# Layer 1's probabilities turned in 32x32 squares on VectorE and placed by transfers, instead of by TensorE

## The chip, the cores and the metric

One NeuronCore of a Trainium2 chip runs the whole program. The metric is the time of one execution on the device in microseconds (us). A core has five engines, each with its own queue of instructions: TensorE (PE in the rows, its weight loads PEld), VectorE (DVE), ScalarE (ACT), GpSimd (POOL) and SyncE (SP), which here only issues transfers. The engines are ordered against each other by semaphores alone.

## The reference

Two layers, each attention followed by a feed-forward part, on x of 8 batches x 128 tokens x 512 features in float32. The change is in the attention of layer 1, which has 32 heads of 128:

```
h_q = (rmsnorm(layernorm(x)) @ w_q.T);  h_k = ctx @ w_k.T;  h_v = ctx @ w_v.T     # (b, 128, 32, 128)
score = einsum('bqhd,bkhd->bhqk', h_q, h_k) + position_bias[None]
score = softmax(where(mask, score, -inf));  score = where(mask, score, 0)
attn = einsum('bhqk,bkhd->bqhd', score, h_v).reshape(b, lq, 32 * 128)
out = hidden_states + attn @ w_out.T
```

The second product sums over the keys k. TensorE sums over the partitions of its operands, and the softmax leaves the probabilities with the queries on the partitions, so each 128x128 square (one batch of one head) has to be transposed before that product.

## The kernel before, in words

Layer 1 runs as 16 iterations of two heads each: the first one written out, 14 in a hardware loop, the last one written out. `Layer.steps(j, kind)` gives the order of the work of head j (0 or 1) in an iteration as a list of tokens; every engine walks the same list and does its own part of each token. All eight batches of a head are handled in two halves u of four batches (512 columns).

The tokens are: `K`, `Q` (projections of keys and queries, 12 matmuls of 512 columns each, one token for each half; inside an iteration they are those of the next head), `V` (four units of 24 matmuls of 256 columns, values of both heads), `S` (scores of a half, L1032), `M` (VectorE adds bias and mask and takes the row maximum, L1504 and L1509), `E` (ScalarE exponentials, L736), `N` (VectorE the inverse sums, L1516 and L1519; GpSimd the multiplication, L1830), `C` (GpSimd adds bias and mask for a coming head), `T` (the transposition of a half), `PV` (four units of two batches, L1074), `O` (the output projection, eight units of six matmuls of 512 columns), `I` (the splitting of a 512 KB weight item into a high and a low part on ScalarE and GpSimd).

A `T` token before the change: TensorE transposes four 128x128 squares into a PSUM bank (`turn_probs`, L1057) once GpSimd has normalised them, ScalarE copies the bank to `P1` (`turned_high`, L748), and `attend` (L1074) waits for that copy. There is one `P1` of 1024 columns for both heads.

The results of `K`, `Q`, `V`, `PV` and `O` go through a ring of four PSUM banks. TensorE may fill a bank again when VectorE (for `PV` first ScalarE, then VectorE) has emptied it; for `K`, `Q` and `V` that is one copy on VectorE (L1478). In an iteration of the loop the order was

```
j=0:  S00 V0 S01 V1 T00 V2 T01 V3 K10 K11 PV00 PV01 Q10 PV02 PV03 Q11
j=1:  S10 K'0 S11 K'1 T10 Q'0 T11 PV10 PV11 Q'1 PV12 PV13 O0 .. O7
```

with TensorE's tokens alone; a name such as T10 is head 1, half 0, and K' and Q' are those of head 0 of the next iteration. SyncE issues the weight items (L625) and the two bias tables (L617, L621), six transfers in an iteration, each behind waits for the buffer that it fills.

Of the kernel before, what the change touches and what calls it, by code (L numbers as in the profile page):

```python
# [135 lines left out]
class Layer:  # L136
# [35 lines left out]
    def steps(self, j, kind):  # L172
        last = kind == "last"
        k, q = [("K", j + 1, u) for u in range(2)], [("Q", j + 1, u) for u in range(2)]
        v = [("V", 0, n) for n in range(self.v_units)]
        s, m, e, n = ([[(kind, j, u)] for u in range(2)] for kind in "SMEN")
        t = [("T", j, u) for u in range(2)]
        pv = [[("PV", p, n) for n in range(4)] for p in range(2)]
        o = [[("O", p, b) for b in range(B)] for p in range(self.heads // 2)]
        item = {n: [] if last and n[0] != "O" else [("I", n, 0)] for n in self.items}  # L180
        c = [] if last and j == 1 else [("C", 1 - j, u) for u in range(2)]
        first, second = s[0] + m[0] + e[0] + n[0] + m[1], s[1] + e[1] + n[1] + c
        if kind == "first" and j == 0:
            return (first + k[:1] + second + k[1:] + t[:1] + q[:1] + t[1:] + item["QA"] + q[1:] + item["O0"] + pv[0])
        if last and j == 0:
            return (first + k[:1] + second + k[1:] + item["O0"] + t[:1] + q[:1] + t[1:] + q[1:])
# [90 lines left out]
def xattn_ffn_kernel(nc, x, ctx_t, stream, mask0, mask1, cos_sin, ident_in, position_bias, ln_weight, b12, b3,  # L277
                     tail_wvd, tail_auxv, tail_wvu, tail_keys, tail_wr, tail_logrel, tail_cols, tail_scalars, out):
    es = ExitStack()
    with es:  # L280
# [3 lines left out]
        def sem(name):  # L284
            return es.enter_context(nc.semaphore(name))
# [10 lines left out]
        P1 = sb("P1", [128, T])  # L296
        OT1 = [sb(f"OT1_{p}", [128, 2, T], F32R) for p in ("hi", "lo")]
        before_layer1_rest = sb("before_layer1_rest", [128, 3 * T])
# [90 lines left out]
        pt_ready = sem("pt_ready")  # L389
        v_turned = sem("v_turned")  # L390
# [208 lines left out]
        def _(sp):  # L599
# [6 lines left out]

            def layer_loads(layer):
                def body(i, last):
                    if layer is L0:
                        names = [t[1] for t in layer.tokens[layer.kind(i)] if t[0] == "I"]  # L610
                    else:
                        names = [n for n in layer.items if not last or n[0] == "O"]
                    for name in names:
                        if not layer.shared_kv and name == "QA":
# [68 lines left out]
        def _(act):  # L683
# [60 lines left out]
            def turned_high(layer, i, j, u):  # L744

                act.wait_ge(t_filled, layer.soft(i, j, u))
                if layer is L1:
                    act.activation(P1[:, u * HALF:(u + 1) * HALF], turned[u][:], ACT.Copy).then_inc(pt_ready, 1)  # L748
                    return
                act.activation(turned_to(j)[0][:, u, :], turned[u][:], ACT.Copy).then_inc(pt_hi, 1)  # L750

            def attention(layer):
# [8 lines left out]
                def body(i, last):  # L761
                    for unit in tokens_of(layer, i, last):
                        if unit[0] == "E":
                            exponentials(layer, i, *unit[1:])
                        elif unit[0] == "T":
# [196 lines left out]
        def _(pe):  # L962
# [97 lines left out]
            def attend(layer, i, j, n):  # L1060
# [3 lines left out]
                if n % 2 == 0:  # L1064

                    pe.wait_ge(pt_ready, layer.soft(i, j, n // 2))
# [5 lines left out]
                for t in range(2):  # L1072
                    b = 2 * n + t
                    mm = pe.matmul(bank[:, t * S:(t + 1) * S], V1[:, b, j * HD:(j + 1) * HD], P1[:, b * S:(b + 1) * S], start=True, stop=True)  # L1074
# [52 lines left out]
            def attention(layer):  # L1127
# [51 lines left out]
                def body(i, last):  # L1179
                    for unit in tokens_of(layer, i, last):  # L1180
# [4 lines left out]
                        elif unit[0] == "T":  # L1185
                            turn_probs(layer, i, *unit[1:])
# [168 lines left out]
        def _(dve):  # L1355
# [182 lines left out]

            def attention(layer):
                def body(i, last):  # L1540
                    for unit in tokens_of(layer, i, last):
                        if unit[0] == "M":
# [460 lines left out]
```

## Time and profile before

| | |
|---|---|
| median of 3 runs | 1591.83 us (1591.37 to 1593.44) |
| the profiled execution's own time | 1593.17 us |
| its span, first to last instruction | 1591.1 us |
| TensorE busy (matmuls) | 98% of the span |
| VectorE, ScalarE, GpSimd busy | 56%, 40%, 38% |
| mean granted TensorE clock | 0.998 of full speed |

In the timelines the columns are start in us, duration in us, engine, line, operation, out<-in, count, and in brackets the idle time of the engine ahead of the instruction and what ended it. Matmuls overlap: the distance from one start to the next is what one costs, not its duration. "SPq" rows are SyncE's issues of transfers; their duration is that of the issue, not of the transfer.

### The profile page before, as it was taken

What the parts mean: (1) busy time and instruction counts of PE and PEld (TensorE: products, weight loads), DVE (VectorE), ACT (ScalarE), POOL (GpSimd) and SP (SyncE); (2) the same over time, 40 slices, a digit from 0 to 9 for tenths busy, and PEclk for the clock granted to TensorE, in tenths of its full rate; (3) what the DMA queues carried; (4) which work ended last, traced back from release to release, by engine and by line L of the source; (5) the groups of instructions that cost most, each with busy time, mean ns of one, the idle gap of its engine ahead of it and who ended that gap; (6) DMA issues with size and microseconds to landing.
All of it is one profiled execution on the core that took longest, in us unless ns stands there. A gap on an engine that the chain in (4) does not pass through costs nothing.

```text
span 1591.1 us, 25161 instructions
## 1 busy us (share of the span) xinstructions
PE 1561.9 (98%) x8793; PEld 1339.9 (84%) x8793; DVE 886.8 (56%) x1592; ACT 644.1 (40%) x1764; POOL 602.0 (38%) x403
## 2 busy tenths in 40 slices
PE   5999999999999999999999999999999999999998
PEld 4788888888888887888988888888888888888885
DVE  7767676666767677374444444444444444444456
ACT  5655465554645555333322222322223232323235
POOL 3544454444535424614333334242424242424220
PEclk9999999999999999999999999999999999999999
DMA  5101111010101002102010101010101111111101
GB/s 199 40 27 41 40 40 40 26 40 26 53 23 43 27 14 73 40 10 91 29 56 28 56 28 56 28 54 30 56 28 43 41 46 38 43 41 37 46 1 53
DMA packets 27000, 68.88 MB, mean 43 GB/s; under 512 B 4211, under 2 KB 9781, under 8 KB 26965
## 3 DMA queue, kind: packets, MB, share of 16 engines
q1 hardware_dynamic: 26676, 68.22, 12.8%
q8 instruction: 21, 0.34, 0.1%
q10 hardware_dynamic: 288, 0.20, 0.0%
q14 instruction: 15, 0.11, 0.0%
HBM read 66.31 MB, written 2.10 MB: 43 GB/s over the span
## 4 chain that ended last, share of the span: by engine, by line
PE 94%; DVE 3%; ACT 2%; issue 1%; DMA 0%; POOL 0%; DVEq 0%; ACTq 0%
PE ring L981 38%; PE ring L1008 22%; PE ring L996 11%; PE scores L1032 7%; PE ring L1074 4%; PE turned L1057 3%; PE ring L1092 3%; PE ring L1244 1%; PE ring L1227 1%; PE turned L1227 1%; PE scores L1227 1%; ACT probs L736 1%; PE ring L1268 0%; PE ring L1275 0%; DMA xs<-in_x 0%
## 5 line engine op out<-in xcount | busy, mean ns | idle before, releaser
L736 ACT ACTIVATE probs<-probs,nmax 128x128 f32<-128x128 f32 x512 | 199.3, 391 | 374.4 <-DVE nmax L1509 374.4
L1830 POOL TENSOR_TENSOR probs<-probs,rsum 128x512 f32<-128x512 f32 x128 | 133.1, 1040 | 503.4 <-DVE rsum L1519 472.3
L1525 DVE TENSOR_TENSOR xs<-ring,xs 128x512 f32<-128x512 f32 x256 | 172.5, 687 | 105.3 <-PE ring L1008 105.0
L1008 PE MATMUL ring<-wO_hi,PVO 128*128 128x512 f32 x512 | 166.6, 396 | 0.9 <-POOL wO_lo L1819 0.9
L996 PE MATMUL ring<-wKV_hi,cT_hi 128*128 128x256 f32 x512 | 148.5, 290 | 0.0
L996 PE MATMUL ring<-wKV_lo,cT_hi 128*128 128x256 f32 x512 | 144.1, 281 | 0.0
L996 PE MATMUL ring<-wKV_hi,cT_lo 128*128 128x256 f32 x512 | 143.7, 281 | 0.0
L1032 PEld LDWEIGHTS scores<-KT,QT 128*128 128x128 f32 x1024 | 130.4, 191 | 10.8 <-DVE QT L1495 2.7
L1825 POOL TENSOR_TENSOR rot<-rot,table 128x512 f32<-128x512 f32 x80 | 104.0, 1300 | 93.3 <-ACT rot L728 93.3
L1032 PE MATMUL scores<-KT,QT 128*128 128x128 f32 x1024 | 135.3, 275 | 2.9 <-DVE QT L1495 2.1
L1819 POOL TENSOR_TENSOR wO_lo<-raw,wO_hi 128x1024 fp32r<-128x1024 f32 x33 | 79.8, 2419 | 118.6 <-ACT wO_hi L690 118.6
L1008 PEld LDWEIGHTS ring<-wO_hi,PVO 128*128 128x128 f32 x512 | 96.2, 188 | 24.1 <-POOL wO_lo L1819 1.1
L730 ACT ACTIVATE OT_hi<-ring 128x256 fp32r<-128x256 f32 x128 | 47.4, 384 | 169.6 <-PE ring L1074 166.4
L750 ACT ACTIVATE PVO<-turned 128x512 fp32r<-128x512 f32 x64 | 34.8, 594 | 178.3 <-PE turned L1057 178.3
L981 PE MATMUL ring<-xT_hi,wQA_hi 128*128 128x512 f32 x256 | 104.2, 407 | 2.5 <-DVE xT_lo L1386 2.5
L981 PE MATMUL ring<-xT_hi,wQB_hi 128*128 128x512 f32 x256 | 105.2, 411 | 0.0
L1008 PE MATMUL ring<-wO_hi,OT_hi 128*128 128x512 f32 x256 | 102.6, 401 | 0.0
L1478 DVE COPY QT<-ring 128x512 f32<-128x512 f32 x64 | 44.3, 692 | 104.3 <-PE ring L981 104.3
L1008 PE MATMUL ring<-wO_hi,OT_lo 128*128 128x512 f32 x256 | 101.2, 396 | 0.0
L1008 PE MATMUL ring<-wO_lo,OT_hi 128*128 128x512 f32 x256 | 101.2, 395 | 0.0
L1008 PE MATMUL ring<-wO_lo,PVO 128*128 128x512 f32 x256 | 101.1, 395 | 0.0
L981 PE MATMUL ring<-xT_hi,wQA_lo 128*128 128x512 f32 x256 | 101.0, 395 | 0.0
(251 smaller groups left out, 3853.1 us busy)
## 6 DMA issues: line engine op xcount, KB each, us to landing
raw<-in_stream SPq DMA_DIRECT2D x111, 512.0 KB, 3.3
xs<-in_x SPq DMA_DIRECT2D x2, 1024.0 KB, 9.8
table<-in_position_bias SPq DMA_DIRECT2D x32, 64.0 KB, 1.8
out<-xs SPq DMA_DIRECT2D x8, 256.0 KB, 2.1
rot<-in_ctx_t SPq DMA_DIRECT2D x1, 512.0 KB, 8.2
prod<-in_ctx_t SPq DMA_DIRECT2D x1, 512.0 KB, 9.1
neg<-in_ctx_t SPq DMA_DIRECT2D x1, 512.0 KB, 9.6
raw<-in_ctx_t SPq DMA_DIRECT2D x1, 512.0 KB, 10.3
```

What stands on the lines that cost most here:

```text
L736: ins = act.activation(p, p, ACT.Exp, bias=nmax[:, u, t:t + 1], accum_out=ssum[:, u, t:t + 1])
L981: mm = pe.matmul(bank[:], w[a][:, c, :], src[b][:, c, u * HALF:(u + 1) * HALF], start=(c == 0 and k == 0), stop=(c == C - 1 and k == 2))
L996: mm = pe.matmul(bank[:, r * n:(r + 1) * n], cT[a][:, c, b * S:(b + 1) * S], w[e][:, c, :], start=(c == 0 and k == 0), stop=(c == C - 1 an ...
L1008: mm = pe.matmul(bank[:], (OT if layer is L0 else OT1)[a][:, h, b * S:(b + 1) * S], W["O"][e][:, h * D:(h + 1) * D], start=(h == 0 and k = ...
L1032: mm = pe.matmul(score[u][:, t * S:(t + 1) * S], QT[:, at:at + S], KT[:, at:at + S], start=True, stop=True)
L1057: mm = pe.transpose(turned[u][:, t * S:(t + 1) * S], probs[:, u, t * S:(t + 1) * S], ident[:])
L1074: mm = pe.matmul(bank[:, t * S:(t + 1) * S], V1[:, b, j * HD:(j + 1) * HD], P1[:, b * S:(b + 1) * S], start=True, stop=True)
L1092: mm = pe.matmul(bank[:, t * 2 * S:(t + 1) * 2 * S].rearrange("p (h q) -> p h q", h=2), v[a][:, b, :], PT_PAIR[e][:, :, b * S:(b + 1) * S] ...
L1525: dve.tensor_tensor(xs[:, b, :], ring[ring_bank(layer, i, unit)][:], xs[:, b, :], ALU.add).then_inc(ring_freed, 1)
L1819: pool.tensor_tensor(dest_lo, raw[slot][:], dest_hi.bitcast(F32), ALU.subtract).then_inc(w_ready, 1)
L1825: pool.tensor_tensor(r, r, table[:, 1:2, :].to_broadcast([128, 4, HD]), ALU.mult).then_inc(rope_sin, 1)
L1830: pool.tensor_tensor(p, p, rsum[:, u, :].rearrange("p (b a) -> p b a", a=1).to_broadcast([128, 4, S]), ALU.mult).then_inc(p_ready, 1)
```

## The change

`T` in layer 1 becomes something else. VectorE transposes a half in 32x32 squares (`turn_blocks`): within each 128x128 square the 16 small squares are each turned in place, into a buffer `blocks`. What is still missing is that small square (a, g) has to go to place (g, a), which moves it across partitions. That is done by transfers inside SBUF: for each half 16 of them, each of 32 partitions x 512 B (16 KB), all issued by SyncE (`move_blocks`), each counting up a semaphore of the half. `attend` waits for the 16 transfers of a half. TensorE's transposes and ScalarE's copies to `P1` are gone in layer 1; `P1` and `blocks` now exist for each head.

In SyncE's list the moves of T00 and T01 stand after the items QA and O0, and those of T10 and T11 at the iteration's end, after KV and QB.

The second head's scores move into the first head's part, and the `PV` units move:

```
j=0:  S00 V0 S01 V1 [T00] V2 [T01] V3 K10 K11 Q10 PV00 PV01 S10 Q11 PV02 PV03 S11
j=1:  K'0 K'1 [T10] Q'0 [T11] Q'1 PV10 PV11 PV12 PV13 O0 .. O7
```

The tokens in brackets are now VectorE's. Before, K'0 stood between S10 and S11, and PV10 and PV11 stood ahead of Q'1. In the first iteration V is already done, and the order is K11 [T00] Q10 [T01] Q11 S10 PV00..PV03 S11; in the last there is no next head, and it is V3 PV00..PV03 [T10] [T11] PV10..PV13.

```diff
@@ Layer.steps
-        first, second = s[0] + m[0] + e[0] + n[0] + m[1], s[1] + e[1] + n[1] + c
+        head = s[0] + m[0] + e[0] + n[0]
+        s1, m1, e1, n1 = ([[(kind, 1, u)] for u in range(2)] for kind in "SMEN")
+        early = s1[0] + m1[0] + e1[0] + n1[0]
+        late = s1[1] + m1[1]
...
         if last:
-            return first + v[:1] + second + v[1:] + pv[0] + t[:1] + t[1:] + pv[1] + o[0]
+            return v[1:2] + e[1] + n[1] + v[2:] + pv[0] + t[:1] + t[1:] + pv[1] + o[0]
         if j == 0:
-            return (first + v[:1] + second + v[1:2] + t[:1] + v[2:3] + t[1:] + item["QA"] + v[3:] + k[:1] + item["O0"]
-                    + k[1:] + pv[0][:2] + q[:1] + pv[0][2:] + q[1:])
+            return (head + m[1] + v[:1] + s[1] + e[1] + n[1] + c + v[1:2] + t[:1] + v[2:3] + t[1:] + item["QA"] + v[3:] + k[:1]
+                    + item["O0"] + k[1:] + q[:1] + pv[0][:2] + early + q[1:] + pv[0][2:] + late)
         k_next, q_next = self.first[:2], self.first[2:]
-        return (first + k_next[:1] + second + k_next[1:] + t[:1] + q_next[:1] + t[1:] + item["KV"] + pv[1][:2] + q_next[1:]
-                + pv[1][2:] + item["QB"] + o[0])
+        return (k_next[:1] + e[1] + n[1] + c + k_next[1:] + t[:1] + q_next[:1] + t[1:] + item["KV"] + q_next[1:]
+                + pv[1] + item["QB"] + o[0])
@@ buffers
-        P1 = sb("P1", [128, T])
+        P1 = [sb(f"P1_{j}", [128, 2, 4, HALF // 4]) for j in range(2)]
+        blocks = [sb(f"blocks_{j}", [128, 2, 4, HALF // 4]) for j in range(2)]
@@ block.sync
+            def move_blocks(i, j, u):
+
+                sp.wait_ge(blocks_turned, i * 4 + 2 * j + u + 1)
+                for g in range(4):
+                    for a in range(4):
+                        sp.dma_start(P1[j][32 * g:32 * g + 32, u, a], blocks[j][32 * a:32 * a + 32, u, g]).then_inc(p_in[j][u], 16)
...
                         names = [n for n in layer.items if not last or n[0] == "O"]
+                        names[2 - last:2 - last] = [(0, 0), (0, 1)]
+                        names += [(1, 0), (1, 1)]
@@ block.scalar, turned_high
-                if layer is L1:
-                    act.activation(P1[:, u * HALF:(u + 1) * HALF], turned[u][:], ACT.Copy).then_inc(pt_ready, 1)
-                    return
@@ block.tensor, attend
-                    pe.wait_ge(pt_ready, layer.soft(i, j, n // 2))
+                    pe.wait_ge(p_in[j][n // 2], i * 256 + 256)
...
                         elif unit[0] == "T":
-                            turn_probs(layer, i, *unit[1:])
+                            if layer is L0:
+                                turn_probs(layer, i, *unit[1:])
@@ block.vector
+            def turn_blocks(i, j, u):
+
+                dve.wait_ge(p_ready, L1.soft(i, j, u))
+                if L1.kind(i) != "first":
+                    dve.wait_ge(p_in[j][u], i * 256)
+                by_keys = probs[:, u, :].rearrange("p (b g c) -> p g b c", b=4, g=4)
+                dve.transpose(blocks[j][:, u].rearrange("p g (b c) -> p g b c", b=4), by_keys).then_inc(blocks_turned, 1)
```

## Rows read from the trace of the kernel before

**Rows 1.** The page, part 1: busy time, share of the span, instructions.
```profile
PE 1561.9 (98%) x8793; PEld 1339.9 (84%) x8793; DVE 886.8 (56%) x1592; ACT 644.1 (40%) x1764; POOL 602.0 (38%) x403
```

**Rows 2.** The page, part 4: the chain of work that ended last, by engine.
```profile
PE 94%; DVE 3%; ACT 2%; issue 1%; DMA 0%; POOL 0%; DVEq 0%; ACTq 0%
```

**Rows 3.** Waits of TensorE: for whom, us in total, times, longest.
```profile
PE turned L1118 <- DVE probs L1414: 13.5, 1, 13.5
...
PE turned L1057 <- POOL probs L1830: 2.1, 3, 1.2
```

**Rows 4.** Timeline of TensorE through one iteration of layer 1's loop.
```profile
1066.38 1.06 PE L1074 MATMUL ring<-P,V 128*128 128x128 f32 x8
...
1078.47 1.05 PE L1032 MATMUL scores<-KT,QT 128*128 128x128 f32 x8
...
1085.92 0.60 PE L1057 MATMUL turned<-ident,probs 128*128 128x128 f32 x4
1086.28 0.37 PE L996 MATMUL ring<-wKV_hi,cT_hi 128*128 128x256 f32 x1
1086.48 0.28 PE L996 MATMUL ring<-wKV_lo,cT_hi 128*128 128x256 f32 x1
1086.60 0.28 PE L996 MATMUL ring<-wKV_hi,cT_lo 128*128 128x256 f32 x1
...
1105.38 1.06 PE L1032 MATMUL scores<-KT,QT 128*128 128x128 f32 x8
...
1115.97 0.60 PE L1057 MATMUL turned<-ident,probs 128*128 128x128 f32 x4
1116.40 1.06 PE L1074 MATMUL ring<-P,V 128*128 128x128 f32 x8
1120.05 1.06 PE L1074 MATMUL ring<-P,V 128*128 128x128 f32 x8
```

**Rows 5.** Timeline of VectorE in the same iteration.
```profile
1083.99 0.17 DVE L1516 RECIPROCAL sinv<-ssum 128x4 f32<-128x4 f32 x1
...
1086.98 0.69 DVE L1478 COPY V<-ring 128x512 f32<-128x512 f32 x1
...
1116.17 0.69 DVE L1478 COPY QT<-ring 128x512 f32<-128x512 f32 x1 [1.62 <-PE ring L981]
```

**Rows 6.** The page, part 5: GpSimd's pass over one half.
```profile
L1830 POOL TENSOR_TENSOR probs<-probs,rsum 128x512 f32<-128x512 f32 x128 | 133.1, 1040 | 503.4 <-DVE rsum L1519 472.3
```

**Rows 7.** Timeline of SyncE at the start: nine issues back to back.
```profile
21.73 0.38 SPq L642 DMA_DIRECT2D neg<-in_mask  x1
...
23.91 0.36 SPq L648 DMA_DIRECT2D tcols<-in_tail_cols  x1
24.31 0.43 SPq L649 DMA_DIRECT2D tsc<-in_tail_scalars  x1
24.78 0.56 SPq L650 DMA_DIRECT2D KM<-in_tail_keys  x1
25.38 0.60 SPq L651 DMA_DIRECT2D wr<-in_tail_wr  x1
```

**Rows 8.** The bias loads by their line: issue duration in ns, min/median/max.
```profile
L617 SPq DMA_DIRECT2D table<-in_position_bias x15: 332/333/343, 717.2 to 1439.8; - x15
```

**Rows 9.** The page, part 6: KB of one, median us from issue to landing.
```profile
table<-in_position_bias SPq DMA_DIRECT2D x32, 64.0 KB, 1.8
```

**Rows 10.** Timeline of TensorE around a wait near the start.
```profile
32.53 0.50 PE L981 MATMUL ring<-xT_hi,wQA_hi 128*128 128x512 f32 x1 [2.50 <-DVE xT_lo L1386]
...
36.98 1.05 PE L1032 MATMUL scores<-KT,QT 128*128 128x128 f32 x8
```

**Rows 11.** One 1-us window behind that wait; after the engines: clock, DMA share, GB/s.
```profile
33.00:34.00 1.00, 1.00 (x4) 0.81 (x3) 1.00 (x2) 0.12 (x1) 1.00 (x2) 0.50 0.00 0
```

**Rows 12.** Timelines of the last iteration: TensorE's PV, VectorE's work behind it.
```profile
1534.76 2.17 PE L1074 MATMUL ring<-P,V 128*128 128x128 f32 x16
...
1536.93 0.87 DVE L1473 TENSOR_TENSOR OT_lo<-ring,OT_hi 128x256 fp32r<-128x256 f32 x2 [0.24 <-ACT OT_hi L730]
```

More of the change, by code:

```diff
@@ L181, in steps @@
         c = [] if last and j == 1 else [("C", 1 - j, u) for u in range(2)]
-        first, second = s[0] + m[0] + e[0] + n[0] + m[1], s[1] + e[1] + n[1] + c
+        head = s[0] + m[0] + e[0] + n[0]
+        s1, m1, e1, n1 = ([[(kind, 1, u)] for u in range(2)] for kind in "SMEN")
+        early = s1[0] + m1[0] + e1[0] + n1[0]
+        late = s1[1] + m1[1]
         if kind == "first" and j == 0:
-            return (first + k[:1] + second + k[1:] + t[:1] + q[:1] + t[1:] + item["QA"] + q[1:] + item["O0"] + pv[0])
+            return (head + m[1] + k[:1] + s[1] + e[1] + n[1] + c + k[1:] + t[:1] + q[:1] + t[1:] + item["QA"] + q[1:]
+                    + early + item["O0"] + pv[0] + late)
         if last and j == 0:
-            return (first + k[:1] + second + k[1:] + item["O0"] + t[:1] + q[:1] + t[1:] + q[1:])
+            return (head + m[1] + k[:1] + s[1] + e[1] + n[1] + c + k[1:] + item["O0"] + t[:1] + q[:1] + t[1:] + q[1:]
+                    + early + v[:1] + late)
         if last:
-            return first + v[:1] + second + v[1:] + pv[0] + t[:1] + t[1:] + pv[1] + o[0]
+            return v[1:2] + e[1] + n[1] + v[2:] + pv[0] + t[:1] + t[1:] + pv[1] + o[0]
         if j == 0:
-            return (first + v[:1] + second + v[1:2] + t[:1] + v[2:3] + t[1:] + item["QA"] + v[3:] + k[:1] + item["O0"]
-                    + k[1:] + pv[0][:2] + q[:1] + pv[0][2:] + q[1:])
+            return (head + m[1] + v[:1] + s[1] + e[1] + n[1] + c + v[1:2] + t[:1] + v[2:3] + t[1:] + item["QA"] + v[3:] + k[:1]
+                    + item["O0"] + k[1:] + q[:1] + pv[0][:2] + early + q[1:] + pv[0][2:] + late)
         k_next, q_next = self.first[:2], self.first[2:]
-        return (first + k_next[:1] + second + k_next[1:] + t[:1] + q_next[:1] + t[1:] + item["KV"] + pv[1][:2] + q_next[1:]
-                + pv[1][2:] + item["QB"] + o[0])
+        return (k_next[:1] + e[1] + n[1] + c + k_next[1:] + t[:1] + q_next[:1] + t[1:] + item["KV"] + q_next[1:]
+                + pv[1] + item["QB"] + o[0])
     def ring(self, i, unit):
@@ L389, in xattn_ffn_kernel @@
         pt_ready = sem("pt_ready")
+        blocks_turned = sem("blocks_turned")
+        p_in = [[sem(f"p_in{j}{u}") for u in range(2)] for j in range(2)]
         v_turned = sem("v_turned")
@@ L764, in body @@
                             exponentials(layer, i, *unit[1:])
-                        elif unit[0] == "T":
+                        elif unit[0] == "T" and layer is L0:
                             turned_high(layer, i, *unit[1:])
@@ L1073, in attend @@
                     b = 2 * n + t
-                    mm = pe.matmul(bank[:, t * S:(t + 1) * S], V1[:, b, j * HD:(j + 1) * HD], P1[:, b * S:(b + 1) * S], start=True, stop=True)
+                    mm = pe.matmul(bank[:, t * S:(t + 1) * S], V1[:, b, j * HD:(j + 1) * HD], P1[j][:, b // 4, :, (b % 4) * 32:(b % 4) * 32 + 32], start=True, stop=True)
                 mm.then_inc(ring_filled, 1)
@@ L1541, in body @@
                     for unit in tokens_of(layer, i, last):
-                        if unit[0] == "M":
+                        if unit[0] == "T" and layer is L1:
+                            turn_blocks(i, *unit[1:])
+                        elif unit[0] == "M":
                             mask_and_max(layer, i, *unit[1:])
```

4 lines of the change are left out of this document (3 added, 1 removed).

## The prediction

> **What bounds the kernel now.** I read the page's busy times first [rows 1]: TensorE 98%, VectorE 56%. The share of a busy PE alone proves little, so the chain of work that ended last comes next [rows 2]: 94% of it is TensorE. Then the waits of TensorE [rows 3]: the longest is 13.5 us once, at the start of the program, and in the 512 transposes of both layers it waited 2.1 us in total. So in layer 1 TensorE simply works through its list, and an iteration costs what its instructions cost: 1066.38 to 1120.05 is 53.67 us from one PV12 to the next [rows 4]. Work taken off TensorE is a gain at full price, and a wait put in front of it is a loss at full price.
>
> **What TensorE saves.** A group of four transposes starts at 1085.92 and the next projection at 1086.28, 0.36 us. That projection's first matmul then takes 0.20 us to the next start (1086.48) where the others take 0.12 (1086.60), 0.08 us for changing over. The group costs 0.44 us; the one at 1115.97, followed by PV, costs 0.43 [rows 4]. Four groups in an iteration: 1.73 us. The reordering joins small groups of float32 matmuls: S and PV without the transposes stood in 8 groups (S00, S01, two of PV, S10, S11, two of PV) and stand in 5 (S00, S01, PV+S twice, PV10 to PV13). Three changeovers of 0.08 us are 0.24 us. Together 1.97 us an iteration, 31.5 us for 16. Without any new wait an iteration lasts 51.7 us.
>
> **What VectorE pays.** Four block transposes of 128x512. No row shows one. Bounds: 0.17 us, a tiny instruction [rows 5], and 1.04 us, GpSimd's pass over the same tile [rows 6]. I take 0.69 us, VectorE's own pass over 128x512 [rows 5]. That makes 2.8 us an iteration on an engine with much idle time. It also places a wait in VectorE's queue: for the normalised half (p_ready). Behind it stand the copies that empty TensorE's ring. The early scores hide it: half 0 of head 1 is normalised well before K'1 is copied. ScalarE loses four copies, which buys nothing, since it isn't on the chain.
>
> **What SyncE pays, and who waits.** This is the term that decides. An iteration gets 64 transfers on one queue that had six. How long is one issue? The bias loads, alone on an empty queue, show 0.33 us [rows 8], and the gap to the next is 0.04 us (23.91 plus 0.36, next at 24.31 [rows 7]), so 0.37 us from start to start is the lower bound. Back to back, the first eight of the nine issues from 21.73 to 25.38 take 3.65 us, 0.46 us each; the largest start to start shown is 0.60 us (24.78 to 25.38), the upper bound [rows 7]. I take 0.43 us, the mean of the two that move little data (0.40 and 0.47 us: 23.91, 24.31, 24.78), because a 16 KB transfer loads the 16 engines lightly. From issue to landing I take the bias load's 1.8 us [rows 9]; what a copy inside SBUF takes is not shown, and 1.0 to 2.5 us moves the sum by 14 us either way.
>
> Head 1, in an iteration of the loop. Let Q'0 start on TensorE at t. K'1's copy starts 0.20 us after that (1116.17 against 1115.97) and lasts 0.69 us [rows 4, 5]; the transpose T10 ends at t+1.6, and with 0.2 us for the semaphore SyncE's first issue is at t+1.8. T11 follows Q'0's copy, ends at t+4.4 and finds SyncE busy until t+8.7. The 16th transfer lands at t + 1.8 + 15 x 0.43 + 1.8 = t+10.05, the 32nd at t + 1.8 + 31 x 0.43 + 1.8 = t+16.9. TensorE has only Q'0 and Q'1 (2.8 us each) in between: it wants half 0 at t+5.6 and, two PV units later, half 1 at t+6.4. It stands 4.5 us before PV10 and 10.5 us in all before PV12 (31 x issue - 2.8 in general). Behind PV12 stand the eight output units, so the whole 10.5 us is lost.
>
> Head 0. V1's copy ends 9.2 us after S00 (1086.98 plus 0.69, against 1078.47 [rows 4, 5]); T00 ends at 9.9, the first issue is at 10.1, and the 32nd transfer lands at 10.1 + 13.3 + 1.8 = 25.2. TensorE wants it at PV02: S10 stood 26.9 us behind S00 (1105.38 [rows 4]); less two transpose groups (0.87) and one pair of PV with its changeover (0.88), plus S10 (0.81), that is 26.0. Hidden, by 0.8 us. The cover is gone once an issue takes over 0.455 us; from there an iteration loses another 31 x issue - 14.1. SyncE's other loads stand behind these moves; their data is needed in the next iteration, over 20 us later, and costs nothing.
>
> The clock. Near the start TensorE waited 2.50 us, and behind it the granted clock is 0.50, so 1.2 GHz [rows 10, 11]. The 12 matmuls from 32.53 to 36.98 took 4.45 us instead of 2.8. A wait of 4 to 6 us should do at least that: 1.65 us for each iteration at the output units (PV10 and PV11 at half clock are inside the wait).
>
> First iteration: between T00 and PV00 lie only Q10, Q11 and S10. PV02 is wanted 7.2 us after K11's end, and half 1 lands at 16.9: 9.7 us, then head 1's 10.5, and twice 1.65: 23.5 us. Last iteration: VectorE is free for T10 about 1.0 us after TensorE's last PV0 unit (1537.8 against 1536.76, the end of 16 matmuls from 1534.76 [rows 12], whose starts lie about 0.1 us apart); T10 then T11's 32nd transfer lands 1.9 + 13.3 + 1.8 = 17.0 us after it, wanted at 0.8: 16.2 plus 1.65, 17.9 us.
>
> **Sum**: 14 x (10.5 + 1.65) = 170; + 23.5 + 17.9 = 211.5; - 31.5 = +180 us. Against the profiled execution's own 1593.2 us that is 1773; the median of the runs lies 1.3 us lower, so 1772 us. With 0.37 us an issue the same sum gives +149 (1741), without the clock's 28 us 1713; with 0.55 it gives about 1890, with 0.60 about 1948.
>
> **A rule against this.** For SyncE's loads of 512 KB the rows agree with what the Trainium skill says (DMA: Bandwidth & Descriptors, section Issuing engines are not separate DMA queues): starting transfers from several engines saves only the issue time, "which is usually small relative to the DMA itself". By that rule the issues cost nothing here, and the sum would be the gain alone, about 1561 us; by the rows 32 issues are 13.8 us against a landing of 1.8 us, and the sum stands.
>
> **Rivals.**
> *The transfers are hidden and it gets faster* (the other side): place PV10 and PV12, price the 31.5 us saved. It needs 31 x issue - 2.8 below the 1.97 us saved, an issue below 0.155 us. Below 0.09 us nothing is left of the wait: 1561 us. For it: the transfers are small and addresses are fixed, while the bias loads compute theirs. Against it: every issue in the trace takes over 0.3 us, fixed addresses too [rows 7, 8]. 5%; the same time, between 1589 and 1595, 1%.
> *SyncE is slower back to back* than 0.55 us, since a queue that never empties may back up; then head 0 waits too: 1890 to 1960 us. For it: 0.60 us at the end of a run of nine issues [rows 7]. Against: small transfers. 8%.
> *The clock stays up*, or transfers inside SBUF land sooner: 1713 to 1745 us, within my range; 15%.
> *VectorE's transpose is dear*, 2 us and more for its small squares: each us more delays the first issue by as much, 16 us in all, within the range. 5%.
> *Slower, but below 1700*: issues of 0.32 us and no clock loss, 4%.
> The forecast as worked out, issues of 0.37 to 0.55 us with the clock falling: 62%.
>
> **The numbers.** 1772 us is the likeliest case. The range of 1700 to 1890 us takes in the bounds on the issue up to 0.55 us, the landing and the clock, 82% of the chance. Within 0.2% is about what a measurement of this kernel can't tell from no change. Faster 5%, same 1%, slower 94%.
>
> **What would show it.** Right: in the changed profile SyncE's issues run in packs of 32 with 0.37 to 0.5 us between starts; TensorE's waits have PV (L1074's line) first in the list, about 32 of them of 4 to 6 us, ended by a transfer; the iteration is near 64 us; the clock is 0.5 behind the second wait. Wrong: an issue under 0.2 us, no wait before PV, an iteration of 52 us. If PV02 waits as well, the issue is over 0.455 us. If the waits are ended by VectorE and not by a transfer, its queue was the cause.

## The result, and the profile after

The changed kernel takes 2005.8 us (median of 4 runs, 2005.29 to 2007.51) against 1592.2 us before: a ratio of 1.260, 95% interval 1.258 to 1.262. The forecast had the sign and the place, but its 1772 us is too low, and so is the upper end of its range, 1890 us. The page of the changed kernel, parts 1, 2, 4, 5 and 6:

```profile
PE 1635.1 (82%) x8537; PEld 1390.9 (69%) x8537; DVE 929.8 (46%) x1656; ACT 612.6 (31%) x1700; POOL 600.7 (30%) x403
...
PEclk9999999999999987887987977978878879779779
...
PE 71%; SPq 16%; issue 6%; DVE 4%; DMA 2%; ACT 1%; POOL 0%; DVEq 0%; ACTq 0%
...
L1090 PE MATMUL ring<-P,V 128*128 128x128 f32 x512 | 115.9, 399 | 340.0 <-DMA P<-blocks 256.2
...
P<-blocks SPq DMA_DIRECT2D x1024, 16.0 KB, 1.8
```

TensorE's share fell from 98% [rows 1] to 82%, and its chain from 94% [rows 2] to 71%. What took its place is SyncE's own issuing, 16% of the chain, with "issue" 6% and the transfers' flight 2%. Ahead of the PV matmuls (the line is now L1090) TensorE stood 340.0 us. From the fifteenth of the 40 slices on (50.1 us each, so from 701 us) the granted clock is below 0.9 of full speed in most slices; the attention of layer 1 begins at 714.55 us. The waits of TensorE (engine, line, for whom; us in total, times, longest):

```profile
PE ring L1090 <- DMA P<-blocks: 256.2, 34, 12.8
PE ring L1090 <- issue: 83.9, 16, 8.1
PE turned L1134 <- DVE probs L1431: 12.9, 1, 12.9
```

The last of the three is the one long wait that was there before [rows 3]. The other two are new: 50 waits, 34 put down to a transfer and 16 to "issue", about three in each iteration where the forecast had two. SyncE's side, in its timeline over one iteration (adjacent issues of one line joined), with two rows of the same pack shown singly:

```profile
1195.63 0.52 SPq L619 DMA_DIRECT2D P<-blocks  x1
1196.21 0.58 SPq L619 DMA_DIRECT2D P<-blocks  x1
...
1195.63 20.15 SPq L619 DMA_DIRECT2D P<-blocks  x32
1216.06 0.35 SPq L640 DMA_DIRECT2D table<-in_position_bias  x1
1216.62 0.88 SPq L644 DMA_DIRECT2D raw<-in_stream  x2
1227.96 20.15 SPq L619 DMA_DIRECT2D P<-blocks  x32
```

One pack of 32 issues takes 20.15 us, 0.63 us from start to start, where 0.43 was forecast. The bias load on the same queue still takes 0.35 us, as it did [rows 8]. The transfers by their source line (issue in ns, min/median/max, first and last start; then the time to landing):

```profile
L619 SPq DMA_DIRECT2D P<-blocks x1024: 507/590/1380, 724.3 to 1947.3; - x171
...
DMA to landing us min/median/max: 1.7/1.8/3.0
```

So an issue is 0.59 us long with 0.04 us to the next, and the landing is the 1.8 us that was assumed. The timeline of TensorE through the same iteration:

```profile
1185.79 1.05 PE L1048 MATMUL scores<-KT,QT 128*128 128x128 f32 x8
...
1207.28 1.06 PE L1090 MATMUL ring<-P,V 128*128 128x128 f32 x8
...
1217.03 2.05 PE L1090 MATMUL ring<-P,V 128*128 128x128 f32 x8 [4.81 <-issue]
...
1239.29 2.05 PE L1090 MATMUL ring<-P,V 128*128 128x128 f32 x8 [7.22 <-DMA P<-blocks]
...
1249.42 2.05 PE L1090 MATMUL ring<-P,V 128*128 128x128 f32 x8 [8.09 <-DMA P<-blocks]
```

These are S00, the first of PV00 and PV01, then PV02, PV10 and PV12. PV02 waits too: head 0 is no longer covered. Each of the three marked groups lasts 2.05 us instead of the 1.06 us of an undisturbed one. Windows behind the waits (length; busy us of PE, PEld, DVE, ACT, POOL; granted clock; DMA share; GB/s):

```profile
1217.00:1218.00 1.00, 0.97 (x4) 1.00 (x5) 0.00 (x0) 0.00 (x0) 0.00 (x0) 0.50 0.71 143
...
1220.00:1221.00 1.00, 1.00 (x5) 0.92 (x5) 0.09 (x1) 0.00 (x0) 0.00 (x0) 0.50 0.59 238
1221.00:1222.00 1.00, 1.00 (x6) 0.80 (x5) 0.97 (x4) 0.00 (x0) 0.04 (x1) 0.95 0.00 0
...
1254.00:1255.00 1.00, 1.00 (x4) 0.81 (x3) 0.69 (x1) 0.00 (x0) 1.00 (x1) 0.50 0.00 0
1255.00:1256.00 1.00, 1.00 (x5) 0.77 (x5) 0.00 (x0) 0.00 (x0) 0.28 (x1) 0.89 0.00 0
```

The clock is at its lower level (0.50) for about 4 us behind PV02, and for about 6 us behind PV12 (1249.4 to 1255.2).

**Where the iteration's time went.** In the forecast's own pieces. The first is S00 to Q'0, forecast 51.7 - 6.4 - 12.0 = 33.3 us; the 12.0 us are the forecast's piece from PV12 to the next S00, 12.09 us before (1066.38 to 1078.47 [rows 4]).

| piece of one iteration | forecast | measured | difference |
|---|---|---|---|
| S00 to Q'0 (1185.79 to 1226.42) | 33.3 | 40.6 | +7.3 |
| Q'0 to PV12 (1226.42 to 1249.42) | 16.9 | 23.0 | +6.1 |
| PV12 to the next S00 (1249.42 to 1264.26) | 12.0 + 1.65 | 14.8 | +1.2 |
| sum | 63.85 | 78.5 | +14.6 |

Over 14 iterations the last row is 205 of the 234 us by which the forecast was too low. The remainder lies in the first iteration (714.55 to 793.29, 78.7 us against 42.4 before, where 21.5 us more were forecast and 36.4 came) and in the last (28.4 us more, where 15.9 were forecast).

### The profile page after: what moved, and what is told of

It is laid out like the page before. It is cut to its first block, busy times and chain, and to the rows that moved or that the text cites. A ratio compares the mean times of both kernels' runs of the same rounds, so it can differ in the third digit from the quotient of the medians.

```text
span 2003.9 us, 25705 instructions
## 1 busy us (share of the span) xinstructions
PE 1635.1 (82%) x8537; PEld 1390.9 (69%) x8537; DVE 929.8 (46%) x1656; ACT 612.6 (31%) x1700; POOL 600.7 (30%) x403
## 4 chain that ended last, share of the span: by engine, by line
PE 71%; SPq 16%; issue 6%; DVE 4%; DMA 2%; ACT 1%; POOL 0%; DVEq 0%; ACTq 0%
PE ring L997 25%; PE ring L1024 19%; SPq L619 16%; PE ring L1012 8%; PE scores L1048 6%; PE ring L1090 4%; PE ring L1108 2%; DMA P<-blocks 2%; PE turned L1073 1%; PE ring L1261 1%; PE ring L1244 1%; DVE blocks L1562 1%; ACT probs L755 1%; PE turned L1244 1%; PE scores L1244 1%
## 5 line engine op out<-in xcount | busy, mean ns | idle before, releaser
L1090 PE MATMUL ring<-P,V 128*128 128x128 f32 x512 | 115.9, 399 | 340.0 <-DMA P<-blocks 256.2
L1090 PEld LDWEIGHTS ring<-P,V 128*128 128x128 f32 x512 | 102.6, 295 | 358.0 <-issue 356.3
L1490 DVE TENSOR_TENSOR OT_lo<-ring,OT_hi 128x256 fp32r<-128x256 f32 x128 | 54.4, 425 | 404.0 <-ACT OT_hi L749 403.7
L1846 POOL TENSOR_TENSOR wQB_lo<-raw,wQB_hi 128x1024 fp32r<-128x1024 f32 x26 | 62.5, 2405 | 384.4 <-ACT wQB_hi L709 384.4
L1048 PE MATMUL scores<-KT,QT 128*128 128x128 f32 x1024 | 150.2, 294 | 1.9 <-DVE QT L1512 1.1
L1048 PEld LDWEIGHTS scores<-KT,QT 128*128 128x128 f32 x1024 | 141.7, 209 | 9.7 <-issue 3.8
L1024 PE MATMUL ring<-wO_hi,OT_hi 128*128 128x512 f32 x256 | 115.5, 451 | 0.0
L1024 PE MATMUL ring<-wO_lo,OT_hi 128*128 128x512 f32 x256 | 112.2, 438 | 0.0
L1024 PE MATMUL ring<-wO_hi,OT_lo 128*128 128x512 f32 x256 | 112.2, 438 | 0.0
```

The lines of the kernel that those rows point to most:

```text
L1024: mm = pe.matmul(bank[:], (OT if layer is L0 else OT1)[a][:, h, b * S:(b + 1) * S], W["O"][e][:, h * D:(h + 1) * D], start=(h == 0 and k = ...
L1048: mm = pe.matmul(score[u][:, t * S:(t + 1) * S], QT[:, at:at + S], KT[:, at:at + S], start=True, stop=True)
L1846: pool.tensor_tensor(dest_lo, raw[slot][:], dest_hi.bitcast(F32), ALU.subtract).then_inc(w_ready, 1)
```

## The experiments

**1. What one issue costs, and by what.** Three things could make 0.59 us of the 0.33 us of a bias load: the source (SBUF instead of HBM), the 32 partitions, or a queue that backs up. The kernel before got five packs of six extra transfers in the first and in the last iteration of layer 1, into an unused buffer in SBUF, and SyncE waited for each pack before the next:

```diff
+                    if layer is L1 and isinstance(i, int):
+                        rest = before_layer1_rest
+                        for k in range(6):
+                            sp.dma_start(rest[32:64, 128 * k:128 * k + 128], ident[0:32, :]).then_inc(probe[0], 16)
+                        sp.wait_ge(probe[0], 192 if last else 96)
...
+                            sp.dma_start(rest[:, 128 * k:128 * k + 128], ident[:]).then_inc(probe[1], 16)
...
+                            sp.dma_start(rest[32:64, 128 * k:128 * k + 128], position_bias[0:32, :]).then_inc(probe[2], 16)
...
+                            sp.dma_start(rest[:, 128 * k:128 * k + 128], position_bias[0:128, :]).then_inc(probe[3], 16)
...
+                            sp.dma_start(rest[32:33, 128 * k:128 * k + 128], ident[0:1, :]).then_inc(probe[4], 16)
```

> The kernel before, with packs of six transfers that nobody waits for, issued by SyncE in the first and the last iteration of layer 1, each pack only when the one before has landed: 32 partitions x 512 B inside SBUF (the form of the change), 128 partitions inside SBUF, 32 partitions from HBM, 128 partitions from HBM, 1 partition inside SBUF. In the changed kernel the first issue of a pack on an empty queue took 0.52 us already, the next ones 0.58. Theory A (the form sets the price: 32 partitions or SBUF as source): the first issue of the first pack is 0.52 us, and some other form stays at the 0.33 us of the bias loads all through. Theory B (only a queue that is backed up is slow, whatever the form): all packs begin near 0.33 us and rise to about 0.6 us. The time of the kernel stays within 1592 to 1600 us.

It took 1594.8 us in its one run (before, on the same chip, 1591.0). The five packs by their source lines, in the order of the edit:

```profile
L630 SPq DMA_DIRECT2D before_layer_rest<-ident x12: 555/591/1304, 733.7 to 1501.5; - x12
...
L633 SPq DMA_DIRECT2D before_layer_rest<-ident x12: 513/601/608, 739.5 to 1506.4; - x12
...
L636 SPq DMA_DIRECT2D before_layer_rest<-in_position_bias x12: 334/421/431, 744.9 to 1510.6; - x12
...
L639 SPq DMA_DIRECT2D before_layer_rest<-in_position_bias x12: 346/432/434, 748.9 to 1514.6; - x12
...
L642 SPq DMA_DIRECT2D before_layer_rest<-ident x12: 556/590/1264, 753.2 to 1520.2; - x12
```

From SBUF to SBUF the median issue is 0.59 to 0.60 us, for 1, 32 and 128 partitions alike; from HBM to SBUF it is 0.42 to 0.43 us back to back and 0.33 us for the first on an empty queue. So between these packs the source makes the difference, not the partitions and not the bytes (0.5 KB to 64 KB). A backlog adds a little, 0.09 us for HBM, and the SBUF packs have 0.51 us as their lowest.

All five packs end in SBUF, so they don't show that a source in SBUF is dear by itself, and three rows show that it isn't the whole rule. The first two are from the kernel before (its eight stores of the result, by their line, and the row that follows the last of [rows 7]), the third is the one transfer for a half of experiment 2:

```profile
L678 SPq DMA_DIRECT2D out<-xs x8: 332/332/343, 1583.6 to 1588.6; - x8
...
26.02 0.58 SPq L652 DMA_DIRECT2D wvd<-in_tail_wvd  x1
...
L617 SPq DMA_DIRECT2D P<-blocks x64: 464/471/517, 721.5 to 1525.4; - x64
```

The stores go from SBUF to HBM, one at a time, and their issue takes 0.33 us like a single bias load. Single transfers from SBUF to SBUF take 0.47 us. And of the loads from HBM at the start, KM and wr take 0.56 and 0.60 us [rows 7] and the one above 0.58 us, so 0.43 us isn't the price of every load either. What the runs show is the price of the change's own kind, both ends in SBUF and back to back; which property of a transfer sets it is open.

**2. One transfer for a half instead of 16.** Everything else of the change stays: VectorE's squares, the order, a wait on a transfer. The small squares are then turned but not moved to their places, so this kernel leaves a part of the work out and its result is wrong; it shows a time only.

```diff
-                for g in range(4):
-                    for a in range(4):
-                        sp.dma_start(P1[j][32 * g:32 * g + 32, u, a], blocks[j][32 * a:32 * a + 32, u, g]).then_inc(p_in[j][u], 16)
+                sp.dma_start(P1[j][:, u], blocks[j][:, u]).then_inc(p_in[j][u], 16)
```

> The changed kernel with one transfer of 128 partitions for each half in place of 16; the small squares then stay at their old partitions, so the product with the values is wrong. Everything else is unchanged: order, VectorE's transposes, a transfer between them and PV. Theory A (the number of issues on SyncE is the whole loss): a half lands 0.35 + 1.8 us behind its transpose, so T10 at t+3.8 against t+5.6 and T11 at t+6.5 against t+6.4; the time is 1592 less 31.5 us, 1561 us, at most 1565. Rival (the new order, VectorE's transposes or the wait for a transfer as such cost time): above 1592 us.

1584.9 us, ratio 0.9956 (0.9939 to 0.9973). All of the loss is gone with 15 of 16 issues. But the gain is 6 us where 31 were expected: an iteration lasts 52.74 us (738.4 us for 14; 53.67 before), so TensorE saves 0.93 us in one and not 1.97. (The span is 8.3 us shorter than before's: 14 times 0.93 is 13.0, the first and last iteration give 7.1 back, and the attention of layer 1 began 2.3 us earlier in this execution.) The timeline of TensorE shows a part of why (PV00 and PV01, then S10; further on PV10 to PV13 and the first output matmul behind them):

```profile
1094.67 1.06 PE L1088 MATMUL ring<-P,V 128*128 128x128 f32 x8
1095.69 1.15 PE L1046 MATMUL scores<-KT,QT 128*128 128x128 f32 x8
...
1112.56 1.06 PE L1088 MATMUL ring<-P,V 128*128 128x128 f32 x8
1113.81 1.13 PE L1088 MATMUL ring<-P,V 128*128 128x128 f32 x8 [0.19 <-DMA P<-blocks]
1114.69 0.48 PE L1022 MATMUL ring<-wO_hi,OT_hi 128*128 128x512 f32 x1
```

From PV to S it is 1.02 us and to the projection behind them 1.93 us for 16 matmuls. Before, a lone group of 8 between two projections took 0.81 us (1120.05 to 1120.86), so two of them 1.62 us.

**3. The order alone.** The new order of the tokens and the buffers for each head, but TensorE's transposes and ScalarE's copies as before (the diff is against the changed kernel, as in all that follow but where the text says otherwise):

```diff
-                sp.wait_ge(blocks_turned, i * 4 + 2 * j + u + 1)
...
+                pass
...
+                if layer is L1:
+                    act.activation(P1[j][:, u].rearrange("p a n -> p (a n)"), turned[u][:], ACT.Copy).then_inc(pt_ready, 1)
+                    return
...
-                    pe.wait_ge(p_in[j][n // 2], i * 256 + 256)
+                    pe.wait_ge(pt_ready, layer.soft(i, j, n // 2))
...
-                            turn_blocks(i, *unit[1:])
+                            pass
```

> The changed kernel's order, its two P1 buffers, but TensorE transposes and ScalarE copies as before; no block transposes and no transfers. Theory A (the order is harmless): only the three changeovers of 0.08 us an iteration are saved, 4 us: 1588 us. Rival (early scores or the ring's new order put a wait in front of TensorE): 1600 us and more, with new waits of TensorE in the list.

1601.4 us, ratio 1.0054 (1.0038 to 1.0071): slower than before, where 3 us less were expected. An iteration is 54.00 us, 0.33 more than before, and the first one is 2.5 us longer, with a new wait of 2.3 us for a ring bank. TensorE's timeline in two places (PV and S merged; PV10 to PV13 and what follows):

```profile
1104.71 1.06 PE L1089 MATMUL ring<-P,V 128*128 128x128 f32 x8
1105.66 1.16 PE L1047 MATMUL scores<-KT,QT 128*128 128x128 f32 x8
...
1123.35 1.95 PE L1089 MATMUL ring<-P,V 128*128 128x128 f32 x16
1125.06 0.48 PE L1023 MATMUL ring<-wO_hi,OT_hi 128*128 128x512 f32 x1
```

PV followed by S takes 0.95 us where a projection behind PV starts after 0.81, and both together 1.86 us to the next projection (1106.57). The four units take 1.71 us where they took 1.62 apart. So joining small float32 groups costs 0.24 us for each PV+S pair, against the one changeover of 0.08 us that the pair saves; twice the remaining 0.16 us is the 0.33 of the iteration. With experiment 2 the balance nearly closes: 1.73 us for the four transpose groups, as forecast, less 0.33 for the order, less 0.56 more in the joined groups there (2.13 us for the four units against 1.71, and 0.07 for each PV+S pair) gives 0.84 us; that iteration lasted 52.80 us (from one S01, 1076.90, to the next, 1129.70), 0.87 less than before.

**4. What the clock costs.** The changed kernel with matmuls that nobody reads, issued just ahead of the three waits, so that TensorE isn't idle in them:

```diff
+                    for _ in range({(0, 2): 20, (1, 0): 27, (1, 2): 34}.get((j, n), 0)):
+                        pe.matmul(turned[0][:], cT[0][:, 0, 0:128], cT[0][:, 0, 0:HALF], start=True, stop=True)
```

> The changed kernel with matmuls that nobody reads (512 columns, into a bank that is idle in layer 1) ahead of the three waits of an iteration: 20 before PV02, 27 before PV10, 34 before PV12, 4.7, 6.3 and 7.9 us at full clock, each less than the wait. Theory A (behind the waits TensorE runs at 1.2 GHz, and that costs 2.1 us behind the first and 2.8 us behind the last wait): the clock stays near 1.0 and an iteration is 4.9 us shorter, 16 times: 1928 us. Rival (the clock is a bystander; what follows the waits is slow for other reasons): 2006 us.

1939.7 us in one run, 66 less than the changed kernel, with a mean granted clock of 0.993 (0.887 there). An iteration is 73.81 us (1164.14 to 1237.95) instead of 78.47, so the clock was worth 4.7 us in each. The transfers still set the time:

```profile
PE ring L1092 <- DMA P<-blocks: 49.8, 47, 6.6
```

47 waits are left, just behind the fillers. The gain was expected to be 78 us.

**5. Two queues.** ScalarE issues 8 of each 16 transfers:

```diff
-                    for a in range(4):
+                    for a in range(2):
...
+            def move_half(i, j, u):
+                act.wait_ge(blocks_turned, i * 4 + 2 * j + u + 1)
+                for g in range(4):
+                    for a in range(2, 4):
+                        act.dma_start(P1[j][32 * g:32 * g + 32, u, a], blocks[j][32 * a:32 * a + 32, u, g]).then_inc(p_in[j][u], 16)
```

> The changed kernel with the same 64 transfers an iteration, but of the 16 of a half ScalarE issues the 8 with a = 2 and 3, SyncE the others. Theory A (each issuing engine pays 0.59 us an issue for itself): the wait before PV02 is gone, head 1's second half lands at t + 1.6 + 15 x 0.63 + 1.8, 12.8 us, against 6.4 wanted, a wait of 6.4 us in place of 17; an iteration of 62 us, 1740 us in all. Rival (the price is made behind the engines, where both queues' transfers are generated or moved): the issues stretch to about 1.2 us on both engines, and the time stays near 2006 us.

1730.6 us in one run (before 1593.4), 275 us less than the changed kernel. The source line on SyncE, the one on ScalarE, and TensorE's wait:

```profile
L619 SPq DMA_DIRECT2D P<-blocks x512: 507/591/1643, 724.2 to 1672.5; - x171
...
L772 ACTq DMA_DIRECT2D P<-blocks x512: 517/612/1541, 724.2 to 1672.9; - x171
```

```profile
PE ring L1098 <- DMA P<-blocks: 98.2, 31, 8.1
```

Half as many issues on each queue, at nearly the same price (0.59 and 0.61 us), and the landing is still 1.8 us at the median on both. So each queue pays its own issues, and it isn't the DMA engines that were full.

**6. Half as many transfers, the same bytes.** One transfer carries square (a, g) of both halves, 32 KB, 16 for a head:

```diff
-                        sp.dma_start(P1[j][32 * g:32 * g + 32, u, a], blocks[j][32 * a:32 * a + 32, u, g]).then_inc(p_in[j][u], 16)
+                        sp.dma_start(P1[j][32 * g:32 * g + 32, :, a], blocks[j][32 * a:32 * a + 32, :, g]).then_inc(p_in[j][0], 16)
```

> The changed kernel with the two halves of a head in one transfer (32 partitions x 2 x 512 B): 16 transfers a head in place of 32, the same bytes. They start when both halves are turned. Theory A (the number of issues): head 0's land 22.6 us behind S00 (wanted at 26.0, hidden); head 1's at t + 4.4 + 15 x 0.63 + 1.8 = 15.7 against 5.6, one wait of 10.1 us and one clock spell of 2.8: an iteration of 65.5 us in place of 78.5, 1798 us in all. Rival (the bytes or their rows set the price): an issue of 1.2 us, and 2006 us or more.

1810.8 us in one run (before 1593.4), 195 less than the changed kernel. By the source line:

```profile
L621 SPq DMA_DIRECT2D P<-blocks x512: 585/597/1314, 723.6 to 1751.6; - x171
```

Twice the bytes raise the issue from 0.590 to 0.597 us. The count of transfers is what costs. It saves less than two queues do. By the edit PV10 now needs all 16, and the first of them can start only when the second half is turned too.

**7. Was the new order part of the loss?** The changed kernel's transfers with the order of before:

```diff
-            return (head + m[1] + v[:1] + s[1] + e[1] + n[1] + c + v[1:2] + t[:1] + v[2:3] + t[1:] + item["QA"] + v[3:] + k[:1]
-                    + item["O0"] + k[1:] + q[:1] + pv[0][:2] + early + q[1:] + pv[0][2:] + late)
+            return (first + v[:1] + second + v[1:2] + t[:1] + v[2:3] + t[1:] + item["QA"] + v[3:] + k[:1] + item["O0"]
+                    + k[1:] + pv[0][:2] + q[:1] + pv[0][2:] + q[1:])
```

> The changed kernel (block transposes, 64 transfers on SyncE) with the order of the kernel before: undoes the other part of the change. Theory A (the transfers are the loss, and the new order gives them a little cover): half 1 of head 0 lands at 31.1 us behind S00, and Q11, S10, K'0, S11, K'1 still lie ahead of Q'0, 1.3 us more than in the change; the rest is the same: 2006 + 16 x 1.3, 2027 us. Rival (the new order itself is a large part of the loss): under 1950 us.

2053.4 us in one run, 48 more than the changed kernel, where 21 more were expected. TensorE stands longer ahead of PV (363.3 us in all, against 340.0). By itself the order costs 0.33 us an iteration (experiment 3); with transfers to cover it wins 48 us on balance, some 3 us an iteration. It was no part of the loss.

**8. Is it the read pattern?** Experiment 2 again (diff against it), with PV reading its operand contiguously instead of in four pieces of 32 columns (the squares are in their old places here too, and the result is wrong):

```diff
-                    mm = pe.matmul(bank[:, t * S:(t + 1) * S], V1[:, b, j * HD:(j + 1) * HD], P1[j][:, b // 4, :, (b % 4) * 32:(b % 4) * 32 + 32], start=True, stop=True)
+                    mm = pe.matmul(bank[:, t * S:(t + 1) * S], V1[:, b, j * HD:(j + 1) * HD], P1[j][:, b // 4, b % 4, :], start=True, stop=True)
```

> The kernel with one transfer a half, but PV reads its 128 columns of P1 in one piece in place of four pieces of 32 with gaps (the columns are the wrong ones, as the transfer already was). In the one-transfer kernel a pair of PV units took 1.02 us where it took 0.95 with TensorE's transposes. Theory A (the gaps cost): 0.95 us again and 0.2 to 0.4 us less an iteration, 3 to 6 us in all, 1580 us. Rival (the gaps are free, the difference comes with the wait for a transfer): 1585 us and 1.02 us.

1584.3 us, ratio 0.9945 (0.9929 to 0.9960); experiment 2 gave 0.9956, within its interval. TensorE's timeline:

```profile
1095.89 1.06 PE L1088 MATMUL ring<-P,V 128*128 128x128 f32 x8
1096.91 1.15 PE L1046 MATMUL scores<-KT,QT 128*128 128x128 f32 x8
```

Still 1.02 us. Reading in pieces costs nothing. What makes the 0.07 us above experiment 3's 0.95 us wasn't found. A wait on a transfer by itself doesn't: in experiment 9 PV00 and PV01 wait for one too, stand alone ahead of a projection, and take 0.81 us as before:

```profile
1107.82 1.05 PE L1091 MATMUL ring<-P,V 128*128 128x128 f32 x8
1108.63 0.48 PE L998 MATMUL ring<-cT_hi,wQA_hi 128*128 128x512 f32 x1
```

**9. An order that covers the issues.** The merged transfers of experiment 6, with T00 and T01 early, the second head's mask held back, and three or more projections between a pack and its reader:

```diff
+            return (s0[0] + m0[0] + e0[0] + n0[0] + m0[1] + k1[:1] + s0[1] + e0[1] + n0[1] + c1 + k1[1:] + q1[:1] + t0
+                    + q1[1:] + item["QA"] + item["O0"] + s1[0] + m1[0] + e1[0] + n1[0] + vs[0] + s1[1] + m1[1]
+                    + vs[1] + e1[1] + n1[1] + c0 + vs[2] + (t1 + vs[3] + pv0 if kind != "first" else []))
...
+        begin = k_next + t1 + pv[0] if kind == "first" else k_next[1:]
+        return begin + item["KV"] + item["QB"] + q_next[:1] + pv[1][:2] + q_next[1:] + pv[1][2:] + o[0]
```

> As the merged one, but with the iteration in another order, so that other work covers the transfers: S00 K10 S01 K11 Q10 [T00 T01] Q11 S10 V0 S11 V1 V2 [T10 T11] V3 PV00 PV01 K'0 PV02 PV03 K'1 Q'0 PV10 PV11 Q'1 PV12 PV13 O. VectorE gets one more wait on its own transposes ahead of head 1's mask. Head 0's transfers run 11 to 21 us behind S00, head 1's 24.5 to 34.6 and land at 36.4, wanted at about 36. Theory A: at most 0.5 us of wait in an iteration, 52 to 52.5 us each, 14 times 1.2 to 1.7 us less than before, some 12 us lost in the first and last iteration: 1580 to 1588 us. Rival (other things that the order disturbs, like the weights' items or the softmax of head 1, come late): above 1592 us.

1601.3 us, ratio 1.0052 (1.0035 to 1.0069), where 1580 to 1588 us were expected. Within the loop it holds: an iteration is 52.70 us (737.8 us from 765.59 to 1503.35 for 14) and TensorE waits in it only before PV10, about 0.6 us. The whole loss lies at the ends: the first iteration lasts 53.7 us instead of 42.4, and the last, with no next head to fill in, 52.3 instead of 44.2 (1503.35 to 1555.60 against 1507.86 to 1552.07).

**10. The ends mended.** (Diff against experiment 9.) The last iteration goes back to TensorE's transposes; in the first one ScalarE issues half of the transfers, later 4 of head 1's 16:

```diff
-                    for a in range(4):
+                    for a in range(2 if L1.kind(i) == "first" else 4 - j):
...
+                act.wait_ge(blocks_turned, i * 4 + 2 * j + 2)
+                for g in range(4):
+                    for a in range(2 if L1.kind(i) == "first" else 4 - j, 4):
+                        act.dma_start(P1[j][32 * g:32 * g + 32, :, a], blocks[j][32 * a:32 * a + 32, :, g]).then_inc(p_in[j][0], 16)
...
+                    if layer.kind(i) == "last":
+                        pe.wait_ge(pt_ready, L1.soft(0, j, n // 2))
```

> The new order with 16 transfers a head, mended where it waited: in the last iteration TensorE transposes and ScalarE copies as before; in the first ScalarE issues half of the transfers of both heads, in the others 4 of head 1's 16. Head 1's last transfer then lands some 2.4 us earlier. Theory A (issues on SyncE were the only thing in the way): no wait of 0.6 us before PV10, an iteration of 52.1 us against 53.67, 14 times 1.55 us is 22 us; the first iteration still costs some 6 us more than before, the last none: 1575 to 1580 us against 1592. Rival (ScalarE's issues delay its exponentials or its copies): an iteration of 53 us and more, 1590 us.

1583.9 us against 1592.6, ratio 0.9938 (0.9924 to 0.9951): faster than both kernels, though 4 us short of what was expected. Part 1 of its page, and S00 of two iterations in TensorE's timeline:

```profile
PE 1540.5 (97%) x8553; PEld 1319.9 (83%) x8553; DVE 926.2 (59%) x1652; ACT 613.1 (39%) x1704; POOL 600.4 (38%) x403
```

```profile
1084.79 1.05 PE L1071 MATMUL scores<-KT,QT 128*128 128x128 f32 x8
...
1136.62 1.05 PE L1071 MATMUL scores<-KT,QT 128*128 128x128 f32 x8
```

An iteration takes 51.84 us (14 of them from 773.75 to 1499.51), 1.83 less than before, so 25.6 us for 14. The last takes 43.4 us (44.2 before). The first gives 15.7 back, 58.1 us (715.67 to 773.75) against 42.4. Of that, 13.1 us are two waits, and neither is for a transfer of the probabilities:

```profile
PE ring L1020 <- DVE OT_lo L1517: 6.6, 1, 6.6
PE ring L1020 <- POOL wQA_lo L1875: 6.5, 1, 6.5
```

One is for a weight item that is split too late in that order, the other for a ring bank. A first iteration that avoids both wasn't tried.

## Why the prediction was right and wrong

**Held.** TensorE's list was the bound, and what was put in front of it cost full price. The place: issues in packs of 32, TensorE standing before PV10 and PV12 for transfers, the clock at 0.50 behind the second wait. VectorE's block transpose lasts 0.70 us (0.69 taken), and the landing is 1.8 us at the median (1.8 taken). The first issue comes 9.84 us behind S00 (10.1; the 0.2 us for the semaphore in it, for which there was no row, was 0.03 us, from the transpose's end at 1195.60 to 1195.63). The working itself holds when fed with the measured issue: the wait of head 1 is 31 x 0.63 - 2.8 = 16.7 us, and Q'0 to PV12 was 23.0 - 6.4 = 16.6; PV02 was to wait from 0.455 us on, by 31 x 0.63 - 14.1 = 5.4 us, and it stood 4.81, to start 31.24 us behind S00 where the forecast wanted it at 26.0, 5.2 us later (VectorE's row below is the transpose that starts head 0's pack).

```profile
1194.90 0.70 DVE L1562 STREAM_TRANSPOSE blocks<-probs 128x512 f32<-128x512 f32 x1
```

**The step that failed: the price of one issue.** The forecast took 0.43 us from loads that came from HBM [rows 7] and called 0.60 us, the largest of these rows, the upper bound, from start to start; its range reached to 0.55 us only. Measured were 0.63 us. The same timeline held it: from start to start three of its nine issues took 0.60 to 0.64 us (22.15 to 22.78, 24.78 to 25.38, and 25.38 to 26.02, the row shown in experiment 1), and the rows picked for the forecast show the least of the three. Experiment 1 shows what the rows couldn't: from SBUF to SBUF an issue is 0.59 us, from HBM 0.42 us in the same pack size. The argument "a 16 KB transfer loads the 16 engines lightly" gave the low value, and was beside the point: the issue is no cheaper for fewer bytes (experiments 1 and 6). In the sum the term is 6.2 us an iteration at head 1 (31 x 0.20) and 5.2 us at head 0, where the cover, 0.8 us wide by the forecast's own figures, was gone: (6.2 + 5.2) x 14 = 160 us, plus most of the 27 us in the first and last iteration. With 0.63 us and a second clock spell of 1.65 us in it the forecast's own formula gives about 1977 us. (Its 1948 us for 0.60 has that second spell; its 1890 us for 0.55 lies between 1877 without and 1900 with it.) The rival "SyncE is slower back to back" named this case with its consequence, and had 8% and 1890 to 1960 us, 46 us short of the time. Its cause, a queue that never empties, is at most a part: the packs of experiment 1 were six long and cost the same, and a single transfer for a half in experiment 2, with more bytes, is already 0.47 us.

**The clock was under-priced.** 1.65 us an iteration was read from one wait of 2.5 us near the start [rows 10]. Experiment 4 gives 4.7 us. At 0.50 the clock stayed for about 6 us behind PV12, against about 3.4 us behind that early wait (32.9 to 36.3 us), and PV02's wait brings a second spell of 4 us: 3.05 x 14 = 43 us more than the forecast's 1.65. That the clock would fall was right; that its price grows with a longer spell and a second one wasn't in the sum.

**TensorE's gain was over-priced, and it didn't matter here.** The 1.73 us for the four groups held (experiments 2 and 3), the 0.24 us for joined groups has the wrong sign (they cost 0.33), and where the probabilities come by transfer the joined groups cost about 0.5 more. The forecast took 0.08 us as a price for every changeover from one pair of rows, and that holds; what it left out is what two small float32 groups cost next to each other. A row that it used for another purpose shows it: the 16 PV matmuls of [rows 12] take 2.00 us (1534.76 to 1536.76), where two groups apart take 1.62. In the changed kernel this hardly shows: all four removed groups stood ahead of PV02 or PV12, whose times the transfers set.

**The rivals.** Hidden transfers (5%) fell: no issue took under 0.5 us. By the Trainium skill (DMA: Bandwidth & Descriptors, section Issuing engines are not separate DMA queues) issue time is "usually small relative to the DMA itself"; here 32 issues took 20.15 us against a landing of 1.8 us, and the measurement decides. That several issuing engines save just their issue time, as the same section has it, agrees with experiment 5: 275 us from a second queue, at 0.59 us an issue on SyncE and 0.61 on ScalarE. "The clock stays up" didn't come of itself; forced in experiment 4 it is worth 66 us. VectorE's transpose wasn't dear.

**The sum again**, with what was measured: an iteration is 53.67 us before; the forecast's +12.15 - 1.97 = +10.2 becomes +16.7 (head 1) + 5.2 (head 0) + 4.7 (clock) - 1.97 = +24.6; measured 24.83 at the mean of the 14, x 14 = 348. The first and last iteration add 36.4 and 28.4: +413 us. (The last term stays at the 1.97 of the forecast, since the pieces that would have been longer lie ahead of a wait and are hidden.)

## What to carry to other kernels

Price a plan with many small transfers by their number times the issue of its own kind (memory at both ends, queue, back to back), and compare with the work between the first issue and the reader; if no row shows that kind, let the range reach well above the dearest neighbour, because 31 issues multiply every 0.1 us into 3 us. Where a cover is thinner than the uncertainty of what it covers (0.8 us here, for a term of 13), cost the uncovered case as the likeliest beside it. Fewer and larger transfers, a second issuing queue and an order with more work in between turned this loss of 26% into a gain of 0.6%, and then the written-out first and last iterations, which have less to cover with, need a form of their own.

## What the runs showed of the hardware that was not expected

- An issue of SyncE from SBUF to SBUF is 0.59 us back to back and 0.47 us alone (256 KB); a bias load from HBM is 0.42 us back to back and 0.33 us alone, and a store from SBUF to HBM, alone, 0.33 us. In the packs of experiment 1 it made no difference whether 1, 32 or 128 partitions were copied, nor do 16 or 32 KB (experiment 6). Some other loads from HBM took 0.56 to 0.60 us; why is open.
- Small float32 matmul groups cost more next to each other than between projections: 8 in 0.81 us alone, 0.95 with another group of 8 behind them.
- Behind waits of 5 to 8 us the granted clock stayed at 0.50 for 4 to 6 us of full work; filling the waits with matmuls nobody reads gained 66 us.
- Operands read in four pieces of 32 columns cost TensorE nothing against contiguous ones.
